# First attention of a fused transformer block: the near bias spread one chunk ahead, behind the loaded half queries

## The chip, the cores and the metric

The kernel runs on one core of a Trainium2 chip. The metric is the device time of one execution in microseconds. A core has a matrix engine (PE, with its weight loads shown as PEld), a vector engine (DVE), an activation engine (ACT), a general engine (POOL) and a queue that issues transfers (SP). Each works through its own list of instructions in order and waits on semaphores for the others.

## The reference

The program computes attention with a relative position bias, a layer norm, two layers of a local attention network and a last layer norm. The change lies in the first attention:

```python
scores = jnp.einsum('bhid,bhjd->bhij', qh, kh)
rel = jnp.clip(pos[None, :] - pos[:, None], -K, K) + K          # K = 64
bias_r = jnp.einsum('bhid,rd->bhir', qh, rel_pe)
bias = jnp.take_along_axis(bias_r, jnp.broadcast_to(rel[None, None], (b, h, l, l)), axis=-1)
attn = jax.nn.softmax(scores + bias, axis=-1)
out = jnp.einsum('bhij,bhjd->bhid', attn, vh)
```

Here there is one sequence of 4096 tokens with 16 heads of 16 elements. A bias that varies with the position exists only where two positions are less than 64 apart ("near"); beyond that it is one of two constants per query, and these come in with the keys.

## The kernel before, in words

`attend` (from L296) runs over 128 chunks, 16 heads by 8 chunks of 512 queries. A chunk n has 32 key tiles, in 16 pairs s and 8 turns of 4 tiles.

PE, in `chunk` (from L677), does in each turn a value product (`pv_quad`, L641), four slots of other work, and the scores of later pairs (`score`, L626 and L629). Slots 0 to 31 hold matmuls for the row maxima of the chunks that follow (`max_group`, L597 to L603): slots 0 to 15 finish chunk n+1, slots 16 to 31 begin chunk n+2. They go through three shared PSUM banks in turn. In turns 0 and 1 of the first 110 chunks PE also makes the bias of a later block, n+18 (`make_bias`, L652), in two halves that go through the same banks. Slot 6 takes the bank that the first half of that bias was written to, so PE waits there until ACT has read it.

DVE takes the maximum of every such bank (`bank_max`, L846), adds the near bias onto the scores of five pairs of a chunk (`near_add`, L823; pairs 4, 5 and 10 of chunk n in slots 2, 3 and 14, pairs 2 and 3 of chunk n+1 in slots 30 and 31), and in slots 15 to 17 reduces the maxima of chunk n+1 to rows and cuts them in two bf16 parts (`find_max` L829, `cut_high` L836, `cut_low` L840), which PE places in slot 20.

ACT takes the exponentials of the pairs in order (`exp_pair`, L765). Behind pair 5 of each of the first 110 chunks it first waits for `near_ready` (L754) and then copies the first half of the bias of block n+18 into `circle` (`keep_bias`, L756); the second half follows behind pair 7. `out_copy` (L788) reads the chunk's sum as soon as its last value product is done (`pv_done`).

```python
if s == 5:
    act.wait_ge(near_ready, n + 2)
keep_bias(n + NEXT_GEN, s // 7)
```

`circle` holds the bias of two generations of 16 blocks; the wait is there because block n+18 overwrites what the near bias of chunk n+1 is spread from. `near_ready` counts one for each finished near bias, so the value n + 2 stands for the near bias of chunk n+1.

SP loads ahead by two chunks: in its round of chunk n first `max_queries` of chunk n+2, then keys as the scores free them, queries, and, once `pv_done` says that the products of chunk n are done, the values of chunk n+2. So `max_queries` of chunk n+2 is issued behind the values of chunk n+1, which wait for the last value product of chunk n-1. The values come in four transfers for one parity of the chunks and five for the other.

POOL prepares, in `during` (from L532): `make_window` for chunk n+2 waits for `max_cut` (the cut of the maxima of chunk n, which DVE makes in slot 17 of chunk n-1), spreads `near_window` from `circle` by a mask in two tensor products (L496), then waits for `max_queries` of chunk n+2 and copies half of them (`half_q`, L293). `make_near` spreads `near_bias` in the same way, in two products 768 elements wide, or, for the first and last chunk of a head, 640 wide and a memset; it waits until the near bias that lies in its buffer has been added. `copy_block` copies the operands of one later bias block (L293, L530), and once in 16 chunks `load_pair_q` issues six transfers (L476).

Of the kernel before, what the change touches and what calls it, by code (L numbers as in the profile page):

```python
# [35 lines left out]
CHUNKS = N // CH  # L36
# [18 lines left out]
BLOCKS = 2 * CHUNKS  # L55
# [235 lines left out]
def same(pool, out, in_, ones):  # L291

    return pool.tensor_tensor(out, in_, ones[:].to_broadcast(list(in_.shape)), ALU.mult)  # L293


def attend(nc, q_parts, k_parts, v_wide, ident, w_out_T, b_out, ident_f, out_weights, out_bias, v_bias, b_in,  # L296
# [11 lines left out]
    TOTAL = HEADS * CHUNKS  # L308
# [20 lines left out]
    with ExitStack() as ctx:  # L329
# [142 lines left out]
        @block.gpsimd  # L472
        def _(pool):
            def load_pair_q(h):
                for t, which in enumerate(Q_PARTS):
                    pool.dma_start(pair_q[t * D:(t + 1) * D, :, :],  # L476
                                   q_parts[bass.ds(h, 2), which * D:(which + 1) * D, :].rearrange("h d n -> d h n")
                                   ).then_inc(pair_q_in, 16)

            load_pair_q(0)  # L480
            for i in range(2):
                pool.memset(near_window[i][:, :, 0:PAD], 0.0).then_inc(cleared, 1)
                pool.memset(near_window[i][:, :, PAD + SLAB:], 0.0).then_inc(cleared, 1)
                pool.memset(half_q[:, i, :, 0:P // 2], 0.0).then_inc(cleared, 1)
            pool.memset(circle[:, :, :, 0:PAD], 0.0).then_inc(cleared, 1)
            pool.memset(circle[:, :, :, PAD + N:], 0.0).then_inc(cleared, 1)
            pool.memset(one_b[:], 1.0).then_inc(cleared, 1)
            pool.wait_ge(cleared, CLEARED)

            def spread(out, gen, head, c, signal):  # L490

                first, last = (1 if c == 0 else 0), (TPC + 1 if c == CHUNKS - 1 else TPC + 2)
                for side in range(2):
                    at = (TPC * c - 1 + first + side) * P
                    src = circle[:, gen, head, at:at + (last - first) * P].rearrange("p g h (t u) -> p (g h t) u", u=P)
                    ins = pool.tensor_tensor(out[:, first:last, side * P:(side + 1) * P], src,  # L496
                                             band[:, side:side + 1, :].to_broadcast([P, last - first, P]), ALU.mult)
                if first:
                    ins = pool.memset(out[:, 0, :], 0.0)
                if last == TPC + 1:  # L500
                    ins = pool.memset(out[:, TPC + 1, :], 0.0)
                ins.then_inc(signal, 1)

            def make_window(n, gen, head, c):

                if head == 0 and c == 0:
                    pool.wait_ge(bias_read, (n // BLOCKS + 1) * (2 * BLOCKS))
                pool.wait_ge(max_cut, n + 1)
                spread(near_window[c % 2][:, :, PAD:PAD + SLAB], gen, slice(head, head + 1), c, window_ready)
                pool.wait_ge(max_queries_in[c % 2], (n // 2) * QUERY_DMAS + QUERY_DMAS)  # L510
                same(pool, half_q[:, c % 2, :, P // 2:],
                     max_queries[c % 2][:].rearrange("r (t q) -> r t q", q=P)[:, :, P // 2:], one_b
                     ).then_inc(window_ready, 1)

            def make_near(n, gen, head, c):

                if not isinstance(n, int) or n >= 2:
                    pool.wait_ge(near_added, (n - 1) * len(NEAR_PAIRS))
                spread(near_bias[:, c % 2, :, :], gen, slice(head, head + 1), c, near_ready)

            def copy_block(e, b):

                if b == 0:
                    pool.wait_ge(pair_q_in, (e // BLOCKS) * QUERY_DMAS + QUERY_DMAS)
                if not isinstance(e, int) or e >= 2:
                    pool.wait_ge(bias_ready, e * 2 - 2)
                first = P - 1 - (b * BLOCK_U + P // 2) % P - (BLOCK_U - 1)
                same(pool, block_table[b % 2][:], table[:, first:first + BLOCK_W], one_b)
                src = pair_q[:].rearrange("r h (j u) -> r (h j) u", u=P)
                pool.tensor_copy(block_q[b % 2][:], src[:, :, b * BLOCK_U:(b + 1) * BLOCK_U]).then_inc(block_ready, 1)  # L530

            def during(n, i, block):  # L532

                gen, at = (i + 2) // BLOCKS % 2, (i + 2) % BLOCKS
                make_window(n + 2, slice(gen, gen + 1), at // CHUNKS, at % CHUNKS)
                make_near(n + 2, slice(gen, gen + 1), at // CHUNKS, at % CHUNKS)
                if block:
                    b = (i + NEXT_GEN + 1) % BLOCKS
                    copy_block(n + NEXT_GEN + 1, b)
                    if b == BLOCKS - 1:  # L540
                        pool.wait_ge(block_ready, n + NEXT_GEN + 2)
                        if not isinstance(n, int) or n + NEXT_GEN + 2 < TOTAL:
                            load_pair_q((n + NEXT_GEN + 2) // BLOCKS * 2)

            pool.wait_ge(consts_in, 32)
            for b in range(BLOCKS):
                copy_block(b, b)
            pool.wait_ge(block_ready, BLOCKS)
            load_pair_q(2)
            for n in range(2):  # L550
                make_window(n, slice(0, 1), 0, n)
                make_near(n, slice(0, 1), 0, n)
            for e in range(BLOCKS, NEXT_GEN + 1):
                copy_block(e, e % BLOCKS)
            ROUND = 2 * BLOCKS
            full = (TOTAL - NEXT_GEN - 1) // ROUND
            with pool.Fori(0, full) as m:
                for i in range(ROUND):
                    during(m * ROUND + i, i, True)
            for n in range(full * ROUND, TOTAL - 2):  # L560
                during(n, n % ROUND, n + NEXT_GEN + 1 < TOTAL)

        @block.tensor
        def _(pe):
# [1377 lines left out]
def build(nc, ins, out):  # L1942
# [5 lines left out]
    with ExitStack() as ctx:  # L1948
        sb = lambda name, shape, dt=F32: ctx.enter_context(nc.sbuf_tensor(name, shape, dt))
        tokens = sb("tokens", [P, TILES, E])  # L1950
        ident_f = sb("ident_f", [P, P])
        out_weights = sb("out_weights", [P, KE, E])
        out_bias = sb("out_bias", [P, 1, E])
        v_bias = sb("v_bias", [P, KE, 1])
        with ExitStack() as heads:
            table = heads.enter_context(nc.sbuf_tensor("table", [ROWS, CIRCLE + P], BF16))
            keys = [heads.enter_context(nc.sbuf_tensor(f"keys{i}", [ROWS + MROWS, WIN_TILES * P], BF16))
                    for i in range(2)]
            project_heads(nc, ins["x_T"], ins["w_in_T"], ins["b_in"], ins["pe_edges"], ins["rel_T"], table, keys,
                          q_parts, k_parts, v_wide)  # L1960
            attend(nc, q_parts, k_parts, v_wide, ins["ident"], ins["w_out_T"], ins["b_out"], ident_f, out_weights,
                   out_bias, v_bias, ins["b_in"], ins["band"], table, keys, tokens)
        names = "first_stored fixed_in staged_in attn_w_in w_rounded w_split".split()
        early = type("Early", (), {**{n: ctx.enter_context(nc.semaphore("early_" + n)) for n in names}, "rot":
                                   sb("rot", [P, TILES, 4 * LD]), "mask": sb("mask", [P, 2, SLAB]),
                                   "w_stage": sb("w_stage", [P, KE * 3 * INNER]), "wo": sb("wo", [P, KI, E]),
                                   "qk_row": sb("qk_row", [P, 4 * LD]),
                                   "wqkv_hi": sb("wqkv_hi", [P, KE, 3 * INNER], F32R),
                                   "wqkv_lo": sb("wqkv_lo", [P, KE, 3 * INNER], F32R)})
        join_heads(nc, ins["x"], ins["rotary"], ins["masks"], ins["w_qkv"], ins["qk_rows"], ins["w_o"], out_weights,  # L1970
                   out_bias, v_bias, ident_f, early, tokens, first_norm)
        local_layers(nc, ins["w_qkv"], ins["qk_rows"], ins["w_o"], ins["ln_gb"], ins["w_1"], ins["b_1"],
                     ins["w_2"], ins["b_2"], ins["rotary"], ident_f, early, tokens, first_norm, out)
# [53 lines left out]
```

## Time and profile before

| what | value |
|---|---|
| median of 3 runs | 5113.46 us (5109.5 to 5115.11) |
| the profiled execution, own time | 5107.16 us |
| its span, first to last instruction | 5105.4 us |
| PE busy | 4823.4 us (94%) |
| DVE busy | 4234.5 us (83%) |
| ACT busy | 3056.3 us (60%) |
| POOL busy | 1566.6 us (31%) |
| first attention, first to last `out_copy` | 246.0 to 3568.9 us |

A line of a timeline gives the start, the length, the engine, the line of the kernel, the operation and its operands, the number of instructions merged and, in brackets, how long the engine had stood idle before and what ended that. A line of windows gives a stretch, its length, the busy time of each engine, the TensorE clock that was granted (1.00 is the upper of its two levels, 2.4 GHz; 0.50 the lower, 1.2 GHz) and the share and rate of the transfers.

### The profile page before, as it was taken

To read this page: it belongs to the slowest core of one execution; us is meant where nothing else is said; L and a number is where in the kernel's file an instruction comes from. 1 tells how busy PE (TensorE), PEld (TensorE's weight loads), DVE (VectorE), ACT (ScalarE), POOL (GpSimd) and SP (SyncE) were. 2 spreads that over 40 slices of the span, in tenths; PEclk is the share of its full clock that TensorE was granted. 3 is DMA by queue.
4 is the path that set the end of the run, shared out by engine and by line. 5 is a ranking of instruction groups with operands and counts; after the bars stand their busy time and mean duration, and the time that the engine had idled before them with its cause. 6 is when DMAs were issued, how large, how long until landed. Compare 5 with 4: busy or idle time off the path is not lost. (4 is left out here: it accounts for less than half of the span.)

```text
span 5105.4 us, 110426 instructions
## 1 busy us (share of the span) xinstructions
PE 4823.4 (94%) x31204; PEld 2396.7 (47%) x31204; DVE 4234.5 (83%) x8730; ACT 3056.3 (60%) x4636; POOL 1566.6 (31%) x1353
## 2 busy tenths in 40 slices
PE   7699999999999999999999999999799989899899
PEld 4333333333333333333333333333688867788776
DVE  7599899899989989989998999997688844688755
ACT  5366666666666666666666666666576722576621
POOL 3433333333323333323333333331433310233210
PEclk9699999999999999999999999999999999999999
DMA  6412312311222231132122122221300000000000
GB/s 202 86 52 53 60 52 53 62 53 52 54 60 53 53 60 53 51 64 53 52 57 55 53 52 54 53 54 40 136 1 0 13 6 0 18 0 0 21 25 21
DMA packets 255425, 247.24 MB, mean 48 GB/s; under 512 B 85660, under 2 KB 198752, under 8 KB 253408
## 3 DMA queue, kind: packets, MB, share of 16 engines
q1 hardware_dynamic: 244864, 218.08, 16.2%
q0 software_dynamic: 8208, 26.77, 2.8%
q10 hardware_dynamic: 2256, 1.21, 0.1%
q8 instruction: 47, 0.77, 0.1%
q14 instruction: 50, 0.41, 0.0%
HBM read 214.00 MB, written 31.72 MB: 48 GB/s over the span
## 5 line engine op out<-in xcount | busy, mean ns | idle before, releaser
L846 DVE TENSOR_REDUCE group_max<-shared_ps 128x1 f32<-128x512 f32 x4048 | 2661.1, 686 | 279.7 <-PE shared_ps L597 192.1
L765 ACT ACTIVATE probs<-scores 128x1024 f32<-128x1024 f32 x2048 | 1991.7, 1023 | 1030.7 <-DVE scores L823 690.3
L597 PE MATMUL shared_ps<-keys,max_queries 96*128 96x512 bf16 x4052 | 1420.2, 384 | 44.0 <-DMA keys<-k_parts 23.1
L626 PE MATMUL scores<-queries,keys 98*128 98x512 bf16 (+4 forms) x4096 | 1230.0, 369 | 8.6 <-ACT probs L765 5.3
L641 PE MATMUL out_ps<-probs,values 128*17 128x512 f32 x8192 | 1083.2, 601 | 6.8 <-ACT probs L765 0.6
L597 PEld LDWEIGHTS shared_ps<-keys,max_queries 96*128 96x128 bf16 x4052 | 391.5, 97 | 1151.2 <-DVE group_max L846 652.2
L496 POOL TENSOR_TENSOR near_bias<-circle,band 128x768 f32<-128x768 f32 (+1 forms) x256 | 441.8, 1747 | 843.6 <-DVE scores L823 843.6
L626 PEld LDWEIGHTS scores<-queries,keys 98*128 98x128 bf16 x4096 | 368.7, 98 | 303.2 <-ACT probs L765 99.8
L293 POOL TENSOR_TENSOR half_q<-max_queries,one_b 96x256 bf16<-96x256 bf16 x128 | 78.1, 610 | 1361.6 <-DMA max_queries<-q_parts 1361.6
L496 POOL TENSOR_TENSOR near_window<-circle,band 128x768 bf16<-128x768 f32 (+1 forms) x256 | 441.3, 1744 | 19.4 <-DVE max_parts L840 11.6
L1614 ACT ACTIVATE sim_prob<-sim_prob,shift,norm 128x256 f32<-128x256 f32 x512 | 300.6, 591 | 23.6 <-DVE shift L1816 22.6
L641 PEld LDWEIGHTS out_ps<-probs,values 128*17 128x17 f32 x8192 | 136.5, 95 | 307.8 <-issue 283.0
L1349 POOL TENSOR_TENSOR rot_a<-rot_a,rot_b 128x512 f32<-128x512 f32 x64 | 82.2, 1285 | 600.6 <-DVE rot_b L1742 600.6
L823 DVE TENSOR_TENSOR scores<-scores,near_bias 128x192 f32<-128x192 f32 (+2 forms) x768 | 245.2, 335 | 17.4 <-PE scores L626 17.4
L603 PE MATMUL shared_ps<-ident_b,near_window 128*128 128x128 bf16 x1524 | 252.7, 220 | 0.0
L1811 DVE CUSTOM_DVE_ANT_0 sim_prob<-quad,mask 128x256 f32<-128x256 f32 x512 | 181.7, 420 | 45.5 <-issue 45.0
L1680 ACT ACTIVATE gate<-quad,b 128x512 f32<-128x512 f32 x96 | 66.1, 688 | 237.6 <-PE quad L1535 237.6
L1593 ACT ACTIVATE squares<-bank 128x512 f32<-128x512 f32 x128 | 75.5, 590 | 202.3 <-PE bank L1409 202.2
L1547 PE MATMUL bank<-w,hidden 128*128 128x256 f32 (+1 forms) x768 | 190.5, 391 | 1.4 <-DVE hidden L1896 1.4
L1352 POOL TENSOR_TENSOR norm<-norm,layer_expo 128x16 f32<-128x16 f32 x64 | 186.3, 2911 | 11.1 <-DVE norm L1752 7.8
L836 DVE TENSOR_SCALAR max_parts<-row_max 128x4 bf16<-128x4 f32 x128 | 180.5, 1410 | 0.1
L603 PEld LDWEIGHTS shared_ps<-ident_b,near_window 128*128 128x128 bf16 x1524 | 128.7, 98 | 92.1 <-issue 1.1
(213 smaller groups left out, 6205.5 us busy)
## 6 DMA issues: line engine op xcount, KB each, us to landing
keys<-k_parts SPq DMA_DIRECT2D x512, 96.0 KB, 2.2
values<-v_wide SPq DMA_DIRECT2D x448, 68.0 KB, 1.9
keys<-k_parts SPq DMA_DIRECT2D x384, 64.0 KB, 2.0
keys<-k_parts SPq DMA_DIRECT2D x128, 144.0 KB, 2.5
pair_q<-q_parts POOLq DMA_DIRECT2D x48, 256.0 KB, 10.1
keys<-k_parts SPq DMA_DIRECT2D x384, 32.0 KB, 1.8
queries<-q_parts SPq DMA_DIRECT2D x768, 16.0 KB, 1.7
max_queries<-q_parts SPq DMA_DIRECT2D x762, 16.0 KB, 1.6
```

Of the source, the lines that this page charges most:

```text
L496: ins = pool.tensor_tensor(out[:, first:last, side * P:(side + 1) * P], src, band[:, side:side + 1, :].to_broadcast([P, last - first, P]), ...
L597: mm = pe.matmul(bank, max_queries[par][:, t * P:(t + 1) * P], keys[par][0:ROWS, (t + TPC * g) * P:(t + TPC * (g + 1)) * P], start=True, s ...
L603: mm = pe.matmul(bank[:, pos * P:(pos + 1) * P], near_window[par][:, slab, u:u + P], ident_b[:], start=False, stop=i == len(near) - 1)
L626: mm = pe.matmul(out[:, 0:cut], keys[par][:, tile * P:(tile + 1) * P], queries[par][:, 0:cut], start=True, stop=True)
L641: mm = pe.matmul(out_ps[32 * i:32 * i + VW, :], values[par][:, ORDER[4 * q + i], :], probs[(2 * q + i // 2) % 4][:, i % 2, :], start=q == ...
L765: act.activation(probs[s % 4][:], scores[s % 2][:], ACT.Exp).then_inc(exp_done, 1)
L823: ins = dve.tensor_tensor(part, part, near_bias[:, par, slab, u:u + b - a], ALU.add)
L846: dve.tensor_reduce(group_max[par][:, k:k + 1], bank, AX.X, ALU.max).then_inc(max_read, 1)
L1352: pool.tensor_tensor(norm[par][:], norm[par][:], expo[:, 0:2 * LHEADS].rearrange("p (h a) -> p h a", a=1), ALU.pow).then_inc(S.norm_ready, 1)
L1547: mm = pe.matmul(res, hidden[0:rows, i, w * P:(w + 1) * P], w2[0:rows, i, :], start=i == 0, stop=i == HT - 1)
L1614: ins = act.activation(prob[:, h, :], sim[:, h, :], ACT.Exp, bias=shift[:, head:head + 1], scale=norm[par][:, head, :], accum_out=total[:, ...
L1811: ins = dve.tensor_tensor_reduce(sim[:, h, :], quad[:, h // 2, (h % 2) * SLAB:(h % 2 + 1) * SLAB], mask[:, which, :], 1.0, LOWEST, ALU.add ...
```

## The change

POOL makes the near bias of chunk n+1 in the round of chunk n, where it made that of chunk n+2. Within the round its place is the same, behind the window and the half queries of chunk n+2. Ahead of the loop it makes only the near bias of chunk 0, and behind the loop that of the last chunk. No other engine's code is changed.

```diff
                 gen, at = (i + 2) // BLOCKS % 2, (i + 2) % BLOCKS
                 make_window(n + 2, slice(gen, gen + 1), at // CHUNKS, at % CHUNKS)
-                make_near(n + 2, slice(gen, gen + 1), at // CHUNKS, at % CHUNKS)
+                gen, at = (i + 1) // BLOCKS % 2, (i + 1) % BLOCKS
+                make_near(n + 1, slice(gen, gen + 1), at // CHUNKS, at % CHUNKS)
                 if block:
                     b = (i + NEXT_GEN + 1) % BLOCKS
                     copy_block(n + NEXT_GEN + 1, b)
...
             for n in range(2):
                 make_window(n, slice(0, 1), 0, n)
-                make_near(n, slice(0, 1), 0, n)
+            make_near(0, slice(0, 1), 0, 0)
...
             for n in range(full * ROUND, TOTAL - 2):
                 during(n, n % ROUND, n + NEXT_GEN + 1 < TOTAL)
+            last = TOTAL - 1
+            make_near(last, slice(last // BLOCKS % 2, last // BLOCKS % 2 + 1), 1, CHUNKS - 1)
```

POOL ahead of the loop, before: windows, half queries and near biases of chunks 0 and 1, then the operands of bias blocks 16 to 18.

```order
L293 TENSOR_TENSOR half_q<-max_queries,one_b 96x4x64 [waits max_queries_in0]
L496 TENSOR_TENSOR near_bias<-circle,band 128x5x128 x2
L499 MEMSET near_bias 128x256
L496 TENSOR_TENSOR near_window<-circle,band 128x6x128 [waits max_cut]
L496 TENSOR_TENSOR near_window<-circle,band 128x6x128
L293 TENSOR_TENSOR half_q<-max_queries,one_b 96x4x64 [waits max_queries_in1]
L496 TENSOR_TENSOR near_bias<-circle,band 128x6x128 x2
L293 TENSOR_TENSOR block_table<-table,one_b 96x135 [waits bias_ready,pair_q_in]
L530 COPY block_q<-pair_q 96x512
```

The same place now:

```order
L293 TENSOR_TENSOR half_q<-max_queries,one_b 96x4x64 [waits max_queries_in0]
L496 TENSOR_TENSOR near_window<-circle,band 128x6x128 [waits max_cut]
L496 TENSOR_TENSOR near_window<-circle,band 128x6x128
L293 TENSOR_TENSOR half_q<-max_queries,one_b 96x4x64 [waits max_queries_in1]
L496 TENSOR_TENSOR near_bias<-circle,band 128x5x128 x2
L499 MEMSET near_bias 128x256
L293 TENSOR_TENSOR block_table<-table,one_b 96x135 [waits bias_ready,pair_q_in]
L530 COPY block_q<-pair_q 96x512
```

The near bias of chunk 0 has moved behind the window of chunk 1, and that of chunk 1 has left this place.

POOL in the loop, before, where chunk 7 is the last of head 0 (its near bias alone ends with the memset of L501, and the window of chunk 8 follows it):

```order
L293 TENSOR_TENSOR half_q<-max_queries,one_b 96x4x64 [waits max_queries_in1]
L518 REGISTER_ALU
L496 TENSOR_TENSOR near_bias<-circle,band 128x5x128 [waits near_added]
L496 TENSOR_TENSOR near_bias<-circle,band 128x5x128
L501 MEMSET near_bias 128x256
L526 ISA
L293 TENSOR_TENSOR block_table<-table,one_b 96x135 [waits bias_ready]
L530 COPY block_q<-pair_q 96x512
L508 REGISTER_ALU
L496 TENSOR_TENSOR near_window<-circle,band 128x5x128 [waits max_cut]
```

The same place now, from the operands of the bias block on:

```order
L293 TENSOR_TENSOR block_table<-table,one_b 96x135 [waits bias_ready]
L530 COPY block_q<-pair_q 96x512
L508 REGISTER_ALU
L496 TENSOR_TENSOR near_window<-circle,band 128x5x128 [waits max_cut]
L496 TENSOR_TENSOR near_window<-circle,band 128x5x128
L499 MEMSET near_window 128x256
L510 ISA
L293 TENSOR_TENSOR half_q<-max_queries,one_b 96x4x64 [waits max_queries_in0]
L518 REGISTER_ALU
L496 TENSOR_TENSOR near_bias<-circle,band 128x5x128 [waits near_added]
L496 TENSOR_TENSOR near_bias<-circle,band 128x5x128
L501 MEMSET near_bias 128x256
```

The near bias of chunk 7 stood ahead of the window of chunk 8; now it stands behind that window and behind the half queries of chunk 8, and so behind their wait for `max_queries`.

ACT at the copy of the bias, behind pair 5 of a chunk, the same rows before and now:

```order
L765 ACTIVATE probs<-scores 128x1024 [waits pv_done,scores_ready]
L754 ISA [waits near_ready]
L756 ISA [waits bias_ready]
L756 ISA
L756 ACTIVATE circle<-shared_ps 128x2x32x4
```

Nothing moved here; the wait for `near_ready` still names the near bias of chunk n+1, which POOL now makes a round later.

## Rows read from the trace of the kernel before

**Rows 1.** Windows: a stretch of the first attention, its length, busy time of each engine.

```profile
1900.00:2300.00 400.00, 391.82 (x2487) 141.47 (x2486) 364.92 (x667) 260.27 (x303) 133.61 (x120) 1.00 0.23 55
```

**Rows 2.** Tile max_parts: shortest, median and longest cut_high in ns.

```profile
L836 DVE TENSOR_SCALAR max_parts<-row_max x128: 172/1455/5959, 204.1 to 3545.1; 128x4 bf16<-128x4 f32 x128
```

**Rows 3.** Timeline of DVE, one cut_high.

```profile
2034.45 1.45 DVE L836 TENSOR_SCALAR max_parts<-row_max 128x4 bf16<-128x4 f32 x1
```

**Rows 4.** Timeline of POOL over two chunks.

```profile
2010.63 3.59 POOL L496 TENSOR_TENSOR near_window<-circle,band 128x768 bf16<-128x768 f32 x2
2025.34 0.61 POOL L293 TENSOR_TENSOR half_q<-max_queries,one_b 96x256 bf16<-96x256 bf16 x1 [11.13 <-DMA max_queries<-q_parts]
2032.28 3.58 POOL L496 TENSOR_TENSOR near_bias<-circle,band 128x768 f32<-128x768 f32 x2 [6.33 <-DVE scores L823]
...
2050.45 0.61 POOL L293 TENSOR_TENSOR half_q<-max_queries,one_b 96x256 bf16<-96x256 bf16 x1 [10.28 <-DMA max_queries<-q_parts]
```

**Rows 5.** Timeline of ACT over the same chunks.

```profile
2016.99 0.60 ACT L788 ACTIVATE out_copy<-out_ps 128x512 f32<-128x512 f32 x1
...
2024.78 0.38 ACT L756 ACTIVATE circle<-shared_ps 128x256 f32 x1
...
2043.24 0.60 ACT L788 ACTIVATE out_copy<-out_ps 128x512 f32<-128x512 f32 x1
...
2050.84 0.38 ACT L756 ACTIVATE circle<-shared_ps 128x256 f32 x1
...
2068.81 0.60 ACT L788 ACTIVATE out_copy<-out_ps 128x512 f32<-128x512 f32 x1
```

**Rows 6.** Timeline of PE and its weight loads at slot 6 of two chunks.

```profile
2025.21 0.27 PEld L597 LDWEIGHTS shared_ps<-keys,max_queries 96*128 96x128 bf16 x2 [0.16 <-ACT circle L756]
2025.38 0.60 PE L597 MATMUL shared_ps<-keys,max_queries 96*128 96x512 bf16 x2
...
2051.44 0.60 PE L597 MATMUL shared_ps<-keys,max_queries 96*128 96x512 bf16 x2
```

**Rows 7.** Line L756: register steps ahead of keep_bias, shortest, median, longest ns.

```profile
L756 ACTq FUSED_REGOPS  x330: 50/108/193, 226.7 to 3106.9; - x165
```

**Rows 8.** Timeline of POOL ahead of the loop.

```profile
196.78 0.61 POOL L293 TENSOR_TENSOR half_q<-max_queries,one_b 96x256 bf16<-96x256 bf16 x1
...
200.32 0.30 POOL L499 MEMSET near_bias<- 128x256 f32 x1
...
204.10 0.60 POOL L293 TENSOR_TENSOR half_q<-max_queries,one_b 96x256 bf16<-96x256 bf16 x1
204.68 3.55 POOL L496 TENSOR_TENSOR near_bias<-circle,band 128x768 f32<-128x768 f32 x2
```

**Rows 9.** Timeline of ACT: out_copy of chunks 0 and 109.

```profile
246.05 0.60 ACT L788 ACTIVATE out_copy<-out_ps 128x512 f32<-128x512 f32 x1
...
3123.20 0.60 ACT L788 ACTIVATE out_copy<-out_ps 128x512 f32<-128x512 f32 x1
```

**Rows 10.** Waits of PE, 230 to 3600 us: total, times, longest.

```profile
PE shared_ps L597 <- DMA keys<-k_parts: 23.1, 6, 4.1
```

**Rows 11.** Timeline of PE behind the first of these six waits.

```profile
569.05 0.38 PE L597 MATMUL shared_ps<-keys,max_queries 96*128 96x512 bf16 x1 [3.39 <-DMA keys<-k_parts]
```

**Rows 12.** Windows behind that wait, with the granted clock.

```profile
568.00:569.00 1.00, 0.00 (x0) 0.00 (x0) 0.00 (x0) 0.00 (x0) 0.00 (x0) 1.00 0.38 41
...
570.00:571.00 1.00, 1.00 (x4) 0.43 (x3) 0.50 (x2) 0.70 (x1) 0.00 (x0) 0.50 1.22 267
...
576.00:577.00 1.00, 1.00 (x5) 0.30 (x3) 0.58 (x1) 0.89 (x1) 0.00 (x0) 0.89 0.00 0
```

**Rows 13.** Timeline of ACT: out_copy around the first and the last of the six.

```profile
558.88 0.60 ACT L788 ACTIVATE out_copy<-out_ps 128x512 f32<-128x512 f32 x1
590.74 0.60 ACT L788 ACTIVATE out_copy<-out_ps 128x512 f32<-128x512 f32 x1
...
2673.51 0.60 ACT L788 ACTIVATE out_copy<-out_ps 128x512 f32<-128x512 f32 x1
2706.67 0.60 ACT L788 ACTIVATE out_copy<-out_ps 128x512 f32<-128x512 f32 x1
```

## The prediction

> **What bounds the kernel now.** I read the windows first: in 400 us of the first attention PE is busy for 391.8, DVE for 364.9, ACT for 260.3 and POOL for 133.6 [rows 1]. PE sets the pace, DVE is close behind it, and POOL has two thirds of its time free, so its own work costs nothing as long as nobody waits for its order.
>
> Next I read the step that the change seems to be about. `cut_high` is tiny (128x4), its shortest instance takes 172 ns, but the median is 1455 [rows 2]. The one at 2034.45 ends at 2035.90 [rows 3], and POOL's near bias, begun at 2032.28, ends at 2035.86 [rows 4]: DVE stands until POOL's product is over. The near bias starts there because POOL had waited for the last near addition of the chunk, in slot 14, one slot ahead of the maxima's reduction.
>
> Then the timelines of POOL, ACT and PE over two chunks. `half_q` runs only at 2025.34 and 2050.45, after 11.13 and 10.28 us in which POOL waited for `max_queries` [rows 4]. The bias copy of ACT starts at 2024.78 and 2050.84 [rows 5], about when `half_q` runs. And PE's slot 6 at 2025.21 was released by just that copy [rows 6]; the copy is already on the path, with no slack.
>
> Last, what a chunk lasts. The first 109 chunks with a bias, from `out_copy` of chunk 0 to that of chunk 109, take 3123.20 - 246.05 = 2877.15 us, 26.40 each [rows 9]. The two shown take 26.25 and 25.57 [rows 5]. Six longer ones lift the mean: PE waits there for keys, 23.1 us in all [rows 10], and the first and the last of these chunks lasted 31.86 and 33.16 [rows 13].
>
> **What the change does, part by part.**
>
> *The collision taken away.* POOL no longer starts a product at slot 14: it has finished its round by then and waits for `max_cut`, which comes after `cut_high`. So `cut_high` falls to about its shortest time, 1.28 us less on DVE. PE is the bound, and not all of this is PE's. I bound it by nothing below and by the difference of the two chunks shown, 26.25 - 25.57 = 0.68, above. I take 25.57 as the chunk without the collision, and a mean gain of 0.4 per chunk. POOL's work itself (products, copies, the six transfers once in 16 chunks) is the same; only its time changes.
>
> *The wait that is lengthened.* ACT's copy in chunk n waits for the near bias of chunk n+1. Before, POOL made that in chunk n-1, from slot 14 on, and it was there long before the copy. Now it stands in the queue behind `half_q` of chunk n+2, and that waits for `max_queries` of chunk n+2, which SP issues only when chunk n-1 has its last value product and the values have been issued. What is queued behind the waiting copy on ACT: every exponential from pair 6 on; and PE waits for the copy in slot 6. So a chunk gets a new chain, each link from a row:
>
> - last product of chunk n-1 (`out_copy` starts) to `half_q`: 2025.34 - 2016.99 = 8.35, and 2050.45 - 2043.24 = 7.21 with one transfer less [rows 4, 5]; mean 7.78.
> - `half_q` and the near bias behind it: ahead of the loop POOL does just this without a gap, 204.10 to 204.68 + 3.55 = 208.23, so 4.13, and in the narrow form 196.78 to 200.62, so 3.84 [rows 8]. One chunk in four is narrow: 4.06.
> - POOL's end to ACT's copy: a signal between engines, 0.05 (the copy ends at 2025.16, PE's load starts at 2025.21 [rows 5, 6]), and three register steps on ACT that no exponential hides now, 108 ns each [rows 7]: 0.37.
> - start of the copy to PE's slot 6: 2025.38 - 2024.78 = 0.60 [rows 5, 6].
>
> Together 12.81. PE itself needs 2051.44 - 2043.24 = 8.20 from there to slot 6 [rows 5, 6]. It will stand idle for 12.81 - 8.20 = **4.61 us** in every chunk (3.8 to 5.2 by parity and width), at full stop: its list is in order, and the banks that DVE and ACT still hold run dry. From slot 6 to the next last product it needs 2068.81 - 2051.44 = 17.37 as before, with the exponentials one pair ahead of it as before. The next round's loads start from there, so the wait doesn't heal: a chunk lasts 25.57 + 4.61 = 30.18.
>
> *The clock.* The trace holds six stops of this kind, in the same turn, where keys are late. After the first, 3.39 us [rows 11], the granted clock is 1.00 until PE restarts, then 0.50, and 0.89 in the microsecond from 576, so some 6.6 us at the lower level [rows 12]. That chunk lasted 31.86 [rows 13], 2.90 more than 25.57 + 3.39; the last one 33.16 - 25.57 - 4.1 = 3.5, its stop being the longest of the six [rows 10, 13]. All six (the first and the last stand there) lasted 193.15, so beyond six times 25.57 and the 23.1 of stops 16.6 are left, **2.76** each. All my stops are longer than the shortest of the six, which did lose the clock, so I add 2.76 to each chunk; the bounds are 0 and 3.5. The chunk comes to 32.94.
>
> A rule that would make it less: the Trainium skill, "TensorE: Matmul & The Clock Gate", in the section on the HAM clock gate, puts the penalty of the ramp, for modelling, below 1% of a typical kernel's span. By that the clock would add at most 51 us in all, instead of 109 x 2.76 = 301. The six rows speak against it here, since this loop would pay in every pass.
>
> *The sum.* Chunk 0 has its near bias early (no `max_queries` wait ahead of it), so 109 chunks pay: 109 x 32.94 = 3590.5 against 2877.2, +713. In this the six late keys are gone: the pair's transfers now start after the stop, early in a chunk, and the keys they delayed are due a chunk later. The 18 chunks from 110 on have no copy to hold; they gain 18 x 0.4 = 7. Ahead of the loop one near bias of 3.55 [rows 8] no longer stands before the operands that PE needs first: 3 or 4. The near bias of the last chunk, now behind the loop, waits for the same addition as before: nothing. 713 - 7 - 3 = +703. The profiled execution took 5107.16, so 5810; the median before is 0.12% higher, which I leave aside.
>
> **The rivals.**
>
> *The stop costs no clock.* For it: the stops are regular, and the load behind them is dense. Against: six of six lost it. Then 109 x 30.18 = 3289.6, +412, less 10: **5509**. The Trainium skill's rule above lies close to this, at 5560 at most.
>
> *The near bias is in time* and only the collision goes. This needs `half_q` by 2024.78 - 0.37 - 4.13 = 2020.3, 5.1 us before it ran [rows 4, 5]; it decides at that point, and could come about only if the loads of `max_queries` ran ahead, which nothing in the change does. Price: 127 x 0.4 = 51 less, **5056**.
>
> *The clock stays low for longer.* The stop is longer than all but a few of the six, and comes every chunk. If all 17.37 us behind it ran at the lower level, a chunk would cost up to 14 us more, but all six came back within their chunk; if it cost 3.5 every time, 109 x 0.74 = 81 more, 5890.
>
> *The change doesn't do what it says.* It is a move in one list, and the list shows it moved.
>
> **How the numbers follow.** The stop with the clock lost: 0.77. Its own range is 5700 to 5900 (stop 0.4 us either way, 44 us; clock 2 to 3.5). The stop without it, or with the clock lost in some chunks only: 0.12. The clock lost for longer: 0.06. The near bias in time, or a stop that is absorbed: 0.05. I forecast **5810**. The range reaches down to the case without the clock, 5500, and up to 5920. About 0.2% can be told from no change here: faster 0.04, the same 0.01, slower 0.95.
>
> **What would show it.** In the changed profile the bias copy at L756 should be released by POOL's near bias, some 110 times, some 4 us each, and PE's slot 6 by that copy; the near bias should start behind `half_q` without a gap; `cut_high` should have a median near 0.2 us; chunks with a bias should take 30 to 33 us and those without about 24.4 (from chunk 109 to 127 now (3568.9 - 3123.2) / 18 = 24.76, by the table of the profile), and the clock should be 0.50 for about 6 us in each of the former. It is wrong if the copy waits for nothing, or if PE's stop is under 3 us.

## The result and the profile after

The changed kernel takes 5762.92 us in the median (5759.75 to 5773.07, 4 runs) against 5113.15 before: 1.1275 times as long by the means of the runs, 95% interval 1.1256 to 1.1295. The profiled execution took 5764.54, its span is 5762.6. All of the difference lies in the first attention: its last `out_copy` starts at 4226.7 us, where it started at 3568.9 before, 657.8 later, and the two executions differ by 657.4.

The changed kernel's line numbers are three higher from PE's part on (L597 is now L600, L756 is L759). On the page, the engines' busy times and the granted clock by slices; then the wait that is new in the list of PE's waits (total us, times, longest):

```profile
PE 5057.5 (88%) x31204; PEld 2433.0 (42%) x31204; DVE 4105.8 (71%) x8730; ACT 3071.6 (53%) x4636; POOL 1559.9 (27%) x1353
...
PEclk8789899898989889898989889899999999999999
```

```profile
PE shared_ps L600 <- ACT circle L759: 471.0, 109, 5.9
```

PE stands for ACT's bias copy in 109 chunks, 471.0 / 109 = 4.32 us each. In the kernel before its weight load stood there for 0.16 [rows 6]. Who holds that copy is in line L759's own list:

```profile
L759 ACT ACTIVATE circle<-shared_ps x256: 378/384/418, 169.9 to 3766.5; 128x256 f32 x110, 128x256 f32<-128x256 f32 x18
its engine sat idle before it (us, times) until:
  POOL near_bias L496: 383.2, 83
  POOL near_bias L501: 62.5, 13
  POOL near_bias L499: 49.5, 13
```

83 + 13 + 13 = 109 times it is POOL's near bias (the two memsets end the narrow ones). One such chunk, on the timelines of POOL, ACT and PE:

```profile
2041.45 0.61 POOL L293 TENSOR_TENSOR half_q<-max_queries,one_b 96x256 bf16<-96x256 bf16 x1 [12.13 <-DMA max_queries<-q_parts]
2042.02 3.56 POOL L496 TENSOR_TENSOR near_bias<-circle,band 128x768 f32<-128x768 f32 x2
```

```profile
2032.97 0.60 ACT L791 ACTIVATE out_copy<-out_ps 128x512 f32<-128x512 f32 x1
...
2046.00 0.38 ACT L759 ACTIVATE circle<-shared_ps 128x256 f32 x1 [5.17 <-POOL near_bias L496]
```

```profile
2046.43 1.03 PE L600 MATMUL shared_ps<-keys,max_queries 96*128 96x512 bf16 x2 [4.95 <-ACT circle L759]
```

The near bias follows `half_q` without a gap, where it stood 6 us away from it before [rows 4]. It ends at 2045.58, the copy starts at 2046.00, PE goes on at 2046.43, and its pair of matmuls takes 1.03 us where it took 0.60 [rows 6]: the granted clock is 0.50 there, from 2046 to 2049. In the windows of the chunk before that one (a stretch, its length, busy time of PE, PEld, DVE, ACT and POOL, the granted clock, transfers) PE stops at 2009.94. The clock falls to 0.50 by 2012, still within the stop, PE goes on at 2013.54, and the clock stays low until into 2018:

```profile
2009.00:2010.00 1.00, 0.94 (x4) 0.11 (x2) 1.00 (x2) 0.28 (x1) 1.00 (x2) 1.00 0.59 160
2010.00:2011.00 1.00, 0.00 (x0) 0.00 (x0) 0.06 (x1) 0.00 (x0) 1.00 (x2) 1.00 0.00 0
2012.00:2013.00 1.00, 0.00 (x0) 0.00 (x0) 0.00 (x0) 0.00 (x0) 1.00 (x4) 0.50 0.12 39
2016.00:2017.00 1.00, 1.00 (x6) 0.13 (x2) 0.00 (x0) 0.00 (x0) 0.00 (x0) 0.50 0.00 0
2018.00:2019.00 1.00, 1.00 (x5) 0.45 (x4) 0.47 (x2) 0.64 (x1) 0.00 (x0) 0.78 0.00 0
2019.00:2020.00 1.00, 1.00 (x11) 0.13 (x8) 1.00 (x3) 1.00 (x2) 0.00 (x0) 1.00 0.00 0
```

What a chunk with a bias lasts now, from `out_copy` of chunk 0 to that of chunk 109, is (3784.15 - 247.78) / 109 = 32.44 us, against 26.40 [rows 9]:

```profile
247.78 0.60 ACT L791 ACTIVATE out_copy<-out_ps 128x512 f32<-128x512 f32 x1
...
3784.15 0.60 ACT L791 ACTIVATE out_copy<-out_ps 128x512 f32<-128x512 f32 x1
```

109 x 6.04 = 659 is the whole difference; the 18 chunks behind give 3 back ((4226.7 - 3784.15) / 18 = 24.59 against 24.76), and chunk 0 ends 1.7 later. And the collision that was there before is gone, as the tile `max_parts` shows (163 ns where the median was 1455 [rows 2]):

```profile
L839 DVE TENSOR_SCALAR max_parts<-row_max x128: 161/163/1166, 208.3 to 4203.0; 128x4 bf16<-128x4 f32 x128
```

### The profile page after: what moved, and what is told of

Its sections match the earlier page's. It is cut to its first block and busy times, and to the rows that moved or that the text cites. A ratio compares the mean times of both kernels' runs of the same rounds, so it can differ in the third digit from the quotient of the medians.

```text
span 5762.6 us, 110426 instructions
## 1 busy us (share of the span) xinstructions
PE 5057.5 (88%) x31204; PEld 2433.0 (42%) x31204; DVE 4105.8 (71%) x8730; ACT 3071.6 (53%) x4636; POOL 1559.9 (27%) x1353
## 5 line engine op out<-in xcount | busy, mean ns | idle before, releaser
L600 PE MATMUL shared_ps<-keys,max_queries 96*128 96x512 bf16 x4052 | 1511.2, 408 | 471.6 <-ACT circle L759 471.5
L629 PE MATMUL scores<-queries,keys 98*128 98x512 bf16 (+4 forms) x4096 | 1295.7, 386 | 8.8 <-ACT probs L768 6.0
L644 PE MATMUL out_ps<-probs,values 128*17 128x512 f32 x8192 | 1174.2, 647 | 5.4 <-ACT probs L768 0.6
L600 PEld LDWEIGHTS shared_ps<-keys,max_queries 96*128 96x128 bf16 x4052 | 401.7, 100 | 1704.5 <-ACT circle L759 525.5
L629 PEld LDWEIGHTS scores<-queries,keys 98*128 98x128 bf16 x4096 | 382.5, 101 | 363.2 <-ACT probs L768 103.0
L759 ACT ACTIVATE circle<-shared_ps 128x256 f32 (+1 forms) x256 | 98.6, 385 | 542.8 <-POOL near_bias L496 383.2
L1355 POOL TENSOR_TENSOR norm<-norm,layer_expo 128x16 f32<-128x16 f32 x64 | 186.3, 2911 | 11.4 <-DVE norm L1755 8.5
```

The source lines that it names most:

```text
L600: mm = pe.matmul(bank, max_queries[par][:, t * P:(t + 1) * P], keys[par][0:ROWS, (t + TPC * g) * P:(t + TPC * (g + 1)) * P], start=True, s ...
L629: mm = pe.matmul(out[:, 0:cut], keys[par][:, tile * P:(tile + 1) * P], queries[par][:, 0:cut], start=True, stop=True)
L644: mm = pe.matmul(out_ps[32 * i:32 * i + VW, :], values[par][:, ORDER[4 * q + i], :], probs[(2 * q + i // 2) % 4][:, i % 2, :], start=q == ...
L1355: pool.tensor_tensor(norm[par][:], norm[par][:], expo[:, 0:2 * LHEADS].rearrange("p (h a) -> p h a", a=1), ALU.pow).then_inc(S.norm_ready, 1)
```

## The experiments

The theory: the near bias is late because it queues behind `half_q`, which waits for `max_queries`; ACT's guard turns that into a wait, PE stops, and the clock falls with it. The rivals: a near bias made a round later costs by itself (late additions, or sharing with DVE), or the lost time behind each stop is not the clock's. All runs are compared with the kernel before, whose median on the same chip was 5110 (5110.38 for e1, e2, e3 and e5, 5109.64 for e6 and e7).

**e1: the near bias ahead of `half_q`.** POOL's round is otherwise that of the changed kernel.

```diff
                 spread(near_window[c % 2][:, :, PAD:PAD + SLAB], gen, slice(head, head + 1), c, window_ready)
+
+            def make_half(n, c):
+
                 pool.wait_ge(max_queries_in[c % 2], (n // 2) * QUERY_DMAS + QUERY_DMAS)
...
                 make_near(n + 1, slice(gen, gen + 1), at // CHUNKS, at % CHUNKS)
+                make_half(n + 2, (i + 2) % CHUNKS)
...
                 make_window(n, slice(0, 1), 0, n)
+                make_half(n, n)
             make_near(0, slice(0, 1), 0, 0)
```

> The changed kernel with one step moved in POOL's round: the near bias of chunk n+1 stands between the window and the half queries of chunk n+2, so no longer behind the wait for max_queries. Theory (the near bias is late because it queues behind half_q, and ACT's bias copy and then PE wait for it): no stop at the bias copy, chunks with a bias at about 25.6 us in place of 32.4, and since cut_high stays short and the six late keys stay away, 5015 us (4990 to 5060), below the kernel before. Rival (making the near bias a round later is itself what costs, by late near additions or by sharing DVE's path with POOL): still above 5600.

Measured: 5036.38, ratio 0.9855 (0.9839 to 0.9872). PE no longer stands for the copy. Its list of waits starts with the late keys: six as before, but 10.9 us in place of 23.1 [rows 10]:

```profile
PE shared_ps L605 <- DMA keys<-k_parts: 10.9, 6, 2.3
```

```profile
244.14 0.60 ACT L796 ACTIVATE out_copy<-out_ps 128x512 f32<-128x512 f32 x1
...
3055.20 0.60 ACT L796 ACTIVATE out_copy<-out_ps 128x512 f32<-128x512 f32 x1
```

A chunk lasts 25.79 on the mean, and 25.57 and 25.72 in turn where no key is late (3029.63 to 3055.20 and 3003.91 to 3029.63), so 25.65. A near bias one round later costs nothing then: the place behind `half_q` did. The 21 us that are missing from the forecast are the late keys, which did not go entirely, and the alternation of the chunks: (25.79 - 25.6) x 109. This version is the fastest of all that ran.

**e5: the guard only where the ring comes round.** Order of POOL and SP as in the changed kernel; the near bias is as late. The count starts at one, so the guard holds nobody before chunk 14, and DVE's wait is shifted by that one.

```diff
+            act.sem_inc(near_ready, 1)
...
-                            act.wait_ge(near_ready, n + 2)
+                            act.wait_ge(near_ready, (n + 2) // BLOCKS * BLOCKS + 1)
...
-                    dve.wait_ge(near_ready, n + 1)
+                    dve.wait_ge(near_ready, n + 2)
```

> The changed kernel, POOL's and SP's order as they are, with ACT's guard ahead of the bias copy asking for the near biases only where the ring of two generations comes round (once in 16 chunks) in place of every chunk. The near bias is made as late as in the changed kernel. Theory (only that wait turns its lateness into time): the stop is left in 7 of 110 chunks, 7 x 6.9 = 48 us, and the rest takes 25.6 us a chunk: 5065 us (5020 to 5120). Rival (a near bias this late costs by itself, through the additions in slot 30 or through sharing with DVE): above 5600.

Measured: 5127.39, ratio 1.0031 (1.0020 to 1.0042). 636 of the 650 us are gone, so the wait is what turns a late near bias into time. It is 62 us above the forecast. PE's waits say where most of it is:

```profile
PE shared_ps L600 <- DMA keys<-k_parts: 30.6, 6, 5.4
PE shared_ps L600 <- ACT circle L760: 27.6, 6, 4.7
```

Seven stops at the copy were forecast, six are in the list: this guard asks for a new near bias in chunk 14 and in every 16th after it, up to chunk 94, and that makes six of the 110. The six late keys were not forecast: they are back, at 5.1 us each, and with the slow clock behind them their six chunks last 207.6, 54 more than six of 25.65.

I had taken them to be gone with the changed order of POOL; but e5 has that order. The first of the six shows what covers them in the changed kernel. The transfers for the pair of heads (L476) start as long after `out_copy` of chunk 11 in both, 14.21 us in e5 (544.88 - 530.67) and 14.26 in the changed kernel (620.60 - 606.34). The keys behind them are there some 16 us later (561.25 - 544.88 = 16.37; in the kernel before 569.05 - 553.20 = 15.85). In e5 PE needs them at 556.32, after 11.4. In the changed kernel it has stood for the copy until just before, comes to the same matmul at 639.62, after 19.0, and does not wait.

**e3: `max_queries` issued ahead of the values.** POOL's order as in the changed kernel. SP's round now issues the `max_queries` that stood first in the next round.

```diff
+            def ahead(n, par, more):
...
+                load_queries(n + 2, par)
+                if more:
+                    sp.wait_ge(max_ready, (n + 2) * MAX_GROUPS)
+                    load_max_queries(sp, n + 3, 1 - par)
+                sp.wait_ge(pv_done, n * QUADS + QUADS + 2)
+                load_values(n + 2, par)
...
-                    sp.wait_ge(max_ready, (n + 1) * MAX_GROUPS)
-                    load_max_queries(sp, n + 2, par)
```

> The changed kernel, POOL's order as it is, with SP's order changed: max_queries of chunk n+2 is issued ahead of the values of chunk n+1 and so before the last value product of chunk n-1. half_q should start some 4 us sooner. Theory (the chain begins at SP's wait for the last value product): the stop at the bias copy shrinks from 4.3 us to 0 to 1 us, the clock is kept, chunks with a bias take 25.6 to 26.6 us, 5060 us (5010 to 5140). Rival (POOL's own work or the near additions set the end): above 5600.

Measured: 5680.60, ratio 1.1119 (1.1101 to 1.1138): a miss. `half_q` did come 3 us sooner after the last product (4.6 in place of 7.9), and PE hardly stands for the copy any more. But it stands for DVE:

```profile
PE shared_ps L608 <- DVE group_max L857: 346.2, 122, 3.7
```

On DVE's timeline one instruction of 128x64 elements takes 3.68 us, while POOL's near bias runs from 2005.37 to 2008.95:

```profile
2005.35 3.68 DVE L873 TENSOR_TENSOR tokens<-out_sum,inv_sum 128x64 f32 x1
2008.96 0.42 DVE L834 TENSOR_TENSOR scores<-scores,near_bias 128x256 f32<-128x256 f32 x1
```

```profile
2005.37 3.58 POOL L504 TENSOR_TENSOR near_bias<-circle,band 128x768 f32<-128x768 f32 x2
```

It is `finish`, the division of the previous chunk's sum in slot 2, and its group of 128 has a mean of 3433 ns:

```profile
L873 DVE TENSOR_TENSOR tokens<-out_sum,inv_sum 128x64 f32 (+1 forms) x128 | 439.4, 3433 | 0.1
```

So the collision of the kernel before came back under another instruction, and a longer one.

**e6: e3 with the division moved behind the near bias.**

```diff
-                    if before and slot in (1, 2):
-                        (invert, finish)[slot - 1](n - 1)
+                    if before and slot == 1:
+                        invert(n - 1)
+                    if before and slot == 9:
+                        finish(n - 1)
```

> The kernel of e3 (max_queries issued ahead of the values) with one step of DVE moved: the division of the previous chunk's sum (L873 there) in slot 9 in place of slot 2, behind the near bias instead of under it. Theory (in e3 that division, at 3433 ns in place of 215, was held by POOL's near bias as cut_high was in the kernel before, and this gave the time back that the earlier loads had won): the division is short again, what is left is a stop at the bias copy of 4.32 - 3.2 = 1.1 us, chunks with a bias take 26.8 us, and 5150 us in all (5100 to 5210) if so short a stop keeps the clock; 5410 if it loses 2.4 us each to the clock as the longer stops do. Rival (e3's loss has another source, such as the later values): about 5680 as in e3.

Measured: 5209.65, ratio 1.0198 (1.0180 to 1.0216), 471 us less than e3 by one move on DVE. The division takes 216 ns again, and PE's stop at the copy is 140.5 / 109 = 1.29 us:

```profile
PE shared_ps L608 <- ACT circle L767: 140.5, 109, 2.6
```

A chunk lasts (3233.52 - 247.90) / 109 = 27.39, that is 25.65 + 1.29 + 0.45. Stops of this length cost little clock: the mean granted over 1900 to 2300 us is 0.99, where it is 0.90 in the changed kernel. That the time lies 60 us over the forecast is the length of the chunk, 27.39 for 26.8, 64 us for 109 chunks.

```profile
1900.00:2300.00 400.00, 380.57 (x2406) 136.29 (x2404) 335.59 (x644) 253.98 (x295) 125.74 (x111) 0.99 0.19 50
```

**e7: the near bias one step further back**, behind `copy_block`.

```diff
+                if block:
+                    b = (i + NEXT_GEN + 1) % BLOCKS
+                    copy_block(n + NEXT_GEN + 1, b)
                 make_near(n + 1, slice(gen, gen + 1), at // CHUNKS, at % CHUNKS)
                 if block:
-                    b = (i + NEXT_GEN + 1) % BLOCKS
-                    copy_block(n + NEXT_GEN + 1, b)
                     if b == BLOCKS - 1:
```

> The changed kernel with the near bias put one step further back in POOL's round, behind the operands of the bias block (0.36 + 0.61 us). Theory (the end of the near bias is the last link of the chain that sets a chunk's length): each of 109 chunks is 0.97 us longer, 109 x 0.97 = 106, so 5869 us (5840 to 5900). Rival (something else in the chunk has become the bound, and the near bias has slack): no change, 5763.

Measured: 5863.08, ratio 1.1478 (1.1457 to 1.1499), 100 us above the changed kernel. The stop grew to 5.23 us and the chunk from 32.44 to (3882.23 - 249.78) / 109 = 33.33. Of the 0.97 us put ahead of the near bias, 0.91 come out in the stop and 0.89 in the chunk.

```profile
PE shared_ps L601 <- ACT circle L760: 570.3, 109, 7.0
```

**e2: zero matmuls in the stop.** PE's own order is otherwise unchanged.

```diff
+                        if bias and slot == 6:
+                            for z in range(24):
+                                pe.matmul(out_ps[0:PAD, 0:CIRCLE + P], near_window[0][0:ROWS, 0, 0:PAD], table[:],
+                                          start=False, stop=False, skip_group_check=True)
                         max_slot(n, par, bias, slot, ahead)
```

> The changed kernel with 24 matmuls of zero weights (64 x 383 columns each, some 0.16 us) put on PE ahead of its wait in slot 6, added onto the sum as zeros; they fill the stop of 4.3 us and are meant to keep the clock up. Theory (2.55 us of each of the 109 longer chunks is the lost clock): the granted clock stays near 1.00, chunks with a bias take about 29.9 us, 5485 us in all (5440 to 5560). Rival (the 2.55 us are the refilling of DVE and ACT behind the stop): unchanged, 5763 or a little more.

Measured: 5527.65, ratio 1.0815 (1.0797 to 1.0833): 235 us less than the changed kernel, though PE has 2640 matmuls more to do. The copy still waits for the near bias, 386.0 us in 83 waits for the wide ones alone, and PE is busy in its place, with the clock at its upper level:

```profile
1900.00:2300.00 400.00, 393.05 (x2485) 156.16 (x2488) 304.13 (x582) 227.56 (x264) 114.29 (x101) 1.00 0.20 48
```

In the changed kernel the same stretch has 0.90:

```profile
1900.00:2300.00 400.00, 348.04 (x2040) 119.95 (x2032) 287.26 (x551) 215.04 (x248) 104.37 (x98) 0.90 0.20 47
```

A chunk lasts (3549.58 - 252.71) / 109 = 30.25. So of what a changed chunk takes beyond 25.65 and its stop of 4.32, that is 2.47, at least 2.19 is the clock. PE still stood 47.0 us in 61 chunks, while in others the zeros (24 take 4.09 us in the chunk at 2015.83) may have outlasted the stop; that and the refilling of DVE and ACT may share the rest, 0.28, and no run tells them apart.

## Why the prediction was right, and where its sizes were off

The forecast was 5810 with a range of 5500 to 5920; 5762.92 was measured, +650 against +703. The chain from `max_queries` to PE's stop and the clock held, and no rival took its place; of one step, on the late keys, the reason held only in part, and the sizes were off as follows.

- *The collision taken away.* 0.4 a chunk was forecast. The 103 ordinary chunks of the kernel before average (2877.15 - 193.15) / 103 = 26.06, those of e1 25.65, so 0.41. The base was set a little low, 25.57 for 25.65.
- *The stop.* 4.61 forecast, 4.32 measured. The links from the last product to `half_q` (7.27 and 8.48 in the two chunks from 2001 us, for 7.21 and 8.35) and on to the end of the near bias held. PE went on sooner after the copy, 0.43 for 0.60, since that number from the kernel before held work of PE's own; and PE reached slot 6 some 0.2 later.
- *The clock.* 2.76 forecast from the six late keys, 2.47 left over in the profile after, at least 2.19 of it shown by e2 to be the clock. The prediction calls its stop longer than all but a few of the six; at 4.61 it was longer than all of them, the longest being 4.1 [rows 10]. The Trainium skill's figure in "TensorE: Matmul & The Clock Gate", section on the HAM clock gate, below 1% of a typical kernel's span for the ramp, does not hold for this loop: e2 gives 235 of 5763 us, 4%. Its section on HAM oscillation describes the other case, a loop whose waits bring the slow clock back in every pass, and that is this one: the mean clock is 0.89 or 0.90 in each stretch of 400 us read between 300 and 3100 us.
- *The late keys.* They are absent from the changed kernel's list, as forecast. The step gave two reasons: the pair's transfers start after the stop, and they start early in a chunk. The early start alone does not do it: e5 has the same start, and its keys are late. What keeps PE from waiting is that it comes to the keys later, by the stop.
- *The rest.* The chunks without a bias gained 0.17 in place of 0.4. Ahead of the loop I forecast 3 us saved; chunk 0's `out_copy` starts at 247.78 against 246.05 [rows 9], as the stage began later (POOL's first window at 197.76 against 193.55, and it is 194.6 in e1 and 199.6 in e5) and the operands that no longer queue behind a near bias waited 1.6 us for the transfer of their queries. Counted from that first window 2.5 us are saved.

Together: a chunk of 32.44 in place of 32.94 makes 109 x 0.50 = 54 us less, the chunks without a bias 4 more and the start 5 more than forecast; that leaves 45, the difference between +703 and +657.4.

e3 is the miss among the expectations. It weighed only what waits for the near bias, not what DVE does beside it: brought forward by 3 us, the near bias fell on the division.

## What to carry to other kernels

Before a step is moved in an in-order queue, list what the steps ahead of it wait for, and who waits for the step: here a guard that had never been last became last in 109 chunks, because the step went behind a wait for a transfer. A guard that asks for more than the buffer needs (every chunk, where the ring comes round once in 16) costs nothing until then, and is worth narrowing when the order around it changes. And a stop of the matrix engine is to be priced with the clock behind it, from stops of similar length in the same trace.

## What the runs showed of the hardware

POOL's products and some instructions of DVE exclude each other, and it is not the one running product alone that DVE waits for. In e3 the division (two inputs in SBUF) waited through both products of a near bias, 3.68 us for some 0.2 of work, and was let in when the second ended. The Trainium skill, "SBUF — State Buffer", section "Who interferes with whom", says that a DVE instruction with two SBUF inputs contends with a GpSimd instruction that reads SBUF, and that one with at most one such input, outside the two-port modes, does not. The division agrees with the first half: it was held in e3 and takes 216 ns in e6, where it stands behind the near bias. For the second half, `find_max`, with one input in SBUF, takes 0.21 at 2007.16 in the kernel before, and the maximum at 2007.57, which reads PSUM, 0.69, both while the near bias from 2006.02 runs; that is what they take elsewhere. Two near additions, with one input in PSUM, take 0.49 together under the near bias of e6 (2006.28), as beside an idle POOL in e5 (2011.44). But `cut_high` has one input in SBUF too and was held, 1455 ns in the median for 163. By that section it would have to be in a two-port mode; no run here shows whether it is.

The stops show how unevenly the clock answers. Stops of 1.29 us in every chunk left a mean of 0.99 over 1900 to 2300 us, stops of 4.32 one of 0.90. The short ones differ among themselves: in e6 the clock was 0.50 from 2012 to 2014 after a stop of 1.51 us that ended at 2010.13, and 1.00 throughout after one of 1.2 us that ended at 2038.63. Each of the six stops of the kernel before, 3.4 to 4.1 us long, brought 0.50 for 3 us or more. In five of them it began within 0.4 us of PE's restart, in the last it began in the stop, as in the changed kernel's chunk shown above.
